# Gate sums with stationary gate weights, and the rest parts of x made tile by tile inside the counting loop

### What does this kernel compute?

```python
# x [1250, 512], 20000 edges (src, dst), sorted by dst
gates = softmax(x @ gate_W + gate_b)                 # [1250, 4]
top_v, top_i = top_k(gates, 2)
deg = segment_sum(ones, dst)
inv_deg = where(deg > 0, 1 / maximum(deg, 1), 0)
def sage_conv(h, W_l, b_l, W_r):
    aggr = segment_sum(h[src], dst) * inv_deg
    return aggr @ W_l + b_l + h @ W_r
...   # 4 experts x 2 layers with relu, the two chosen ones weighted and added
x = layernorm(x + out)
...   # message stage over the edges, then layernorm(x + messages)
```

### What does the change do?

The gate sums are formed the other way round, with the 4 columns of the gate's weights stationary and XT moving, into banks 4 to 6 as four rows of logits. ScalarE copies them to SBUF (GLT, in the space of INV). Behind the counting loop TensorE turns them into the old layout, in bank 7. HL is made one tile at a time at the end of each range of the counting loop. The maximum of the degrees is taken in two parts, and INV is written only when the logits are turned.

```diff
+    GLT = INV[0:NE, :]
 # scalar_program
-        act.sem_inc(window_read, 2)
+        act.sem_inc(window_read, 1)
+        act.wait_ge(logits_ps, 1)
+        for b, (t0, nt) in enumerate(SPANS):
+            nc.scalar.copy(GLT[:, t0 * P:(t0 + nt) * P], ps[0:NE, 4 + b, 0:nt * P]).then_inc(logits_stored, 1)
+        act.wait_ge(logits_stored, len(SPANS))
+        act.sem_inc(window_read, 1)
...
-        act.wait_ge(low_ready, 1)
+        act.wait_ge(low_ready, NT)
 # vector_program
         dve.wait_ge(high_ready, 1)
-        nc.vector.tensor_tensor(HL[:, :, :], X[:, :, :], HH[:, :, :].bitcast(F32), ALU.subtract).then_inc(low_ready, 1)
...
                 dve.reg_add(done, done, 1)
+            nc.vector.tensor_tensor(HL[:, bass.ds(w, 1), :], X[:, bass.ds(w, 1), :], HH[:, bass.ds(w, 1), :].bitcast(F32), ALU.subtract).then_inc(low_ready, 1)
         step(nc.vector.tensor_copy(keep["present"][:, :, :], cnt))
+        dve.wait_ge(degrees_read, NT - 1)
+        step(nc.vector.tensor_reduce(GX[:, 0:1], degf[:, 0:(NT - 1) * P], AX.X, ALU.max))
         dve.wait_ge(degrees_read, NT)
-        step(nc.vector.tensor_reduce(maxdeg[:, :], degf, AX.X, ALU.max))
+        step(nc.vector.tensor_reduce(GX[:, 1:2], degf[:, (NT - 1) * P:], AX.X, ALU.max))
+        step(nc.vector.tensor_tensor(maxdeg[:, :], GX[:, 0:1], GX[:, 1:2], ALU.max))
         nc.vector.tensor_scalar(large[:, :], maxdeg[:, :], EXACT, None, ALU.is_gt).then_inc(large_ready, 1)
+        dve.wait_ge(gate_ps, 1)
         step(nc.vector.tensor_scalar(INV[:, :], degf, 1.0, None, ALU.max))
 # tensor_program
-        for t in range(NT):
+        for b, (t0, nt) in enumerate(SPANS):
             for k in range(KT):
-                mm = nc.tensor.matmul(ps[:, 7, t * NE:(t + 1) * NE], XT[:, k, t * P:(t + 1) * P], GW[:, k, :], start=(k == 0), stop=(k == KT - 1))
-        mm.then_inc(gate_ps, 1)
+                mm = nc.tensor.matmul(ps[0:NE, 4 + b, 0:nt * P], GW[:, k, :], XT[:, k, t0 * P:(t0 + nt) * P], start=(k == 0), stop=(k == KT - 1))
+        mm.then_inc(logits_ps, 1)
...
         pe.sem_inc(built, 1)
+        pe.wait_ge(logits_stored, len(SPANS))
+        for t in range(NT):
+            mm = nc.tensor.transpose(ps[:, 7, t * NE:(t + 1) * NE], GLT[:, t * P:(t + 1) * P], ident[0:NE, 0:NE])
+        mm.then_inc(gate_ps, 1)
         pe.wait_ge(large_ready, 1)
...
-        pe.wait_ge(low_ready, 1)
+        pe.wait_ge(low_ready, NT)
```

More of the change, by code:

```diff
@@ L173, in experts_stage @@
     tr_ps, tr_read = sem("tr_ps"), sem("tr_read")
-    logits_read = sem("logits_read")
+    logits_read, logits_ps, logits_stored = sem("logits_read"), sem("logits_ps"), sem("logits_stored")
     gate_ps, gate_sub, gate_exp = sem("gate_ps"), sem("gate_sub"), sem("gate_exp")
```

### What did one profiled run look like?

How to read it: one execution, slowest core, us unless ns; L and a number is a source line. 1 busy time by engine, 2 the same in 40 slices (tenths; PEclk the granted TensorE clock), 3 DMA queues, 4 the chain that set the end, 5 groups by cost and what they waited for, 6 DMA issues and landing times.

```text
span 1530.7 us, 26641 instructions
## 1 busy us (share of the span) xinstructions
PE 1430.9 (93%) x5972; PEld 787.1 (51%) x5983; DVE 931.0 (61%) x2457; ACT 508.8 (33%) x1039; POOL 407.1 (27%) x331
## 2 busy tenths in 40 slices
PE   7999999999999899999999399999999999999970
PEld 6998784444444566665666134444444444444430
DVE  7998633211100455665766677787786767667787
ACT  3011220000000555555555413234343534544411
POOL 0000005000000234332232464454455335434200
PEclk8999999999999999999999789999999999999995
DMA  4000242222021444333443255455354444443501
GB/s 144 0 0 0 110 158 103 98 64 103 35 89 42 159 122 133 110 121 112 146 136 117 81 148 158 130 153 156 120 155 144 132 117 148 149 125 113 172 1 67
DMA packets 96798, 167.28 MB, mean 109 GB/s; under 512 B 36398, under 2 KB 36649, under 8 KB 96685
## 3 DMA queue, kind: packets, MB, share of 16 engines
q1 hardware_dynamic: 50989, 90.27, 17.5%
q0 software_dynamic: 45696, 75.84, 17.4%
HBM read 139.83 MB, written 26.07 MB: 108 GB/s over the span
## 4 chain that ended last, share of the span: by engine, by line
PE 87%; DVE 3%; DMA 3%; issue 3%; POOL 1%; ACT 1%; DVEq 1%; ACTq 0%; SPq 0%; POOLq 0%
PE ps L1436 38%; PE ps L896 18%; PE ps L946 9%; PE ps L815 7%; PE ps L931 6%; PE ps L836 3%; PE ps L907 2%; DMA AROW<-counts,LIST 2%; DVE ROW L1202 1%; PE ps L797 1%; PE ps L978 1%; PE ps L856 1%; PE ps L816 1%; PE ps L921 1%; POOL X L1110 1%
## 5 line engine op out<-in xcount | busy, mean ns | idle before, releaser
L1436 PE MATMUL ps<-PR,S 125*128 125x512 f32 x1352 | 601.0, 604 | 27.8 <-ACTq L1297 23.1
L1436 PEld LDWEIGHTS ps<-PR,S 125*128 125x128 f32 x1352 | 249.8, 192 | 339.7 <-issue 339.7
L1106 POOL DMA_INDIRECT X<-x_mid,IDX x152 | 258.4, 1700 | 57.9 <-issue 40.5
L1135 DVE TENSOR_TENSOR PR<-X,X 125x256 f32 (+1 forms) x656 | 219.2, 410 | 84.9 <-PE ps L1437 78.3
L1135 DVE TENSOR_TENSOR PR<-X,shared_kept 125x256 f32 x640 | 218.7, 416 | 79.3 <-PE ps L1437 79.3
L687 DVE TENSOR_TENSOR RL<-H,RH 128x512 fp32r<-128x512 f32 x240 | 156.6, 684 | 103.2 <-ACT RH L400 86.5
L946 PE MATMUL ps<-W,shared_kept 128*128 x384 | 178.3, 597 | 1.1 <-ACT shared_kept L419 1.1
L675 DVE TENSOR_TENSOR AG<-ps,BB 128x512 f32<-128x512 f32 x40 | 27.6, 691 | 229.0 <-PE ps L896 229.0
L896 PE MATMUL ps<-W,shared_kept 128*128 128x512 f32 x320 | 142.4, 598 | 0.0
L896 PE MATMUL ps<-W,XT 128*128 128x512 f32 x320 | 140.6, 592 | 0.0
L931 PE MATMUL ps<-RH,ATS 128*128 128x512 f32 x240 | 116.2, 484 | 3.5 <-DVE RL L687 3.4
(11 more groups left out here) (215 smaller groups left out, 1243.5 us busy)
## 6 DMA issues: line engine op xcount, KB each, us to landing
shared_kept<-in_edge_attr SPq DMA_DIRECT2D x10, 2000.0 KB
X<-in_edge_attr SPq DMA_DIRECT2D x9, 2000.0 KB
hidden<-H SPq DMA_DIRECT2D x40, 256.0 KB, 2.0
W<-in_Wl SPq DMA_DIRECT2D x8, 1024.0 KB, 6.0
W<-in_Wr SPq DMA_DIRECT2D x8, 1024.0 KB, 8.6
BB<-in_bl SPq DMA_DIRECT2D x28, 256.0 KB, 4.3
counts<-X SPq DMA_DIRECT2D x10, 640.0 KB, 3.0
ROW<-x_mid SPq DMA_DIRECT2D x1, 2560.0 KB, 9.7
```

The lines of the kernel that those rows point to most:

```text
L1106: nc.gpsimd.indirect_dma_start(out=X1[half][0:EP, j, :], out_offset=None, in_=dram["x_mid"], in_offset=bass.IndirectOffsetOnAxis(ap=IDX[0: ...
L1135: ins = nc.vector.tensor_tensor(PR[c % 2][0:EP, tiles, j * EXT:(j + 1) * EXT], X1[half][0:EP, tiles, bass.ds(off[j], EXT)], X2[half][0:EP, ...
L1436: nc.tensor.matmul(bank, onehot, PR[c % 2][0:EP, j, :], start=False, stop=True, skip_group_check=True)
```

### What were the times without the change?

| what | value |
|---|---|
| time, median of 3 runs | 1533.33 us (1532.11 to 1533.35) |
| profiled execution, its own time | 1532.78 us |
| its span | 1530.7 us |
| TensorE products, busy | 1430.9 us (93%) |
| VectorE, busy | 931.0 us (61%) |
| ScalarE, busy | 508.8 us (33%) |
| GpSimd, busy | 407.1 us (27%) |
| mean granted TensorE clock | 0.965 of full |

### What was expected?

Up to the aggregation the kernel was taken as a relay between TensorE and VectorE, with VectorE pacing the counting. 7.5 us gained at the fifth pair less 2.7 us for pieces left about 4.8 us: 1528.5 us, range 1525 to 1533.

### Did it help?

New time over old: 0.9925, so faster.

The changed kernel takes 1522.84 us (median of four executions, 1518.98 to 1523.59), the kernel before 1533.34 us in the same comparison. The ratio is 0.9925 with a 95% interval of 0.9909 to 0.9941: 10.5 us faster. The forecast was 1528.5 us, so the direction was right and the size less than half of it.

The account below looks back on a forecast made before the run.

Parts of the forecast that it names:

- The price of the new gate products: Gate stage on TensorE: twelve products at 0.44 us per 512 columns, about 4.4 us at full clock, 8.8 at half, 6.5 taken.
- The clock: Gate stage: the granted clock fell from full to half during the old stage, so about 6.5 us was taken for the new.
- The length of the old stage: Old gate stage: TensorE spends 14.10 us on 80 gate products and opens the counting at 31.82 us.
- The ten pieces: Counting loop on VectorE: the subtraction returns in ten pieces of about 0.55 us; 0.3 us at nine changes, 2.7 us given back.
- VectorE's start: Opening of the counting: without the 5.49 us subtraction first, pairs start near 23 us; fifth pair from 34.23 to about 26.8.
- The tail: End of the counting: TensorE's start of the aggregation stays where it is relative to the last pair; counted neutral.
- Passing to the end: After the counting: what is left of the gain, about 4.8 us, passes down the TensorE chain to the end.

### Why was the prediction right in direction and wrong in size?

**Main cause.** The kernel is faster because TensorE's granted clock stays at full through the gate sums and the opening of the counting. With the old products it fell from full to half in every profile taken, between 18 and 21 us; with the new ones it stayed at full through the gate stage in every profile. The executions at large agree. The share of the clock that was not granted, times the span, averages 52.6 us over 25 executions of the kernel before and 42.2 us over the four of the changed one: 10.4 us less, the size of the whole gain of 10.5 us (an estimate, as not all work goes with the clock). Why the clock falls under the old products stays open: with 21 or 51 dense products put among them it fell as well in the profiles, though with 51 the times of four executions in ten suggest that it held.

**Where the gain lies.** In the profiles that came with the measured times the neighbour sums start 5.6 us apart. Kernels cut at the start of the neighbour sums, with all that follows left out, took 177.06 us before and 168.38 us changed, 8.7 us apart. With the gate sums changed and the rest parts left in front the cut kernel took 171.15 us, so in the cut kernels the gate sums are worth 5.9 us and the moved rest parts 2.8 us on top. The whole kernel does not show those 2.8 us: with the rest parts left in front it took 1522.82 us, as much as the changed one, over four executions that spread by 5 us. With the rest parts alone moved and the old gate sums the whole kernel took 1532.91 us, no gain. Gate sums and rest parts form a relay: the later of TensorE and VectorE opens the counting.

**The price of the new gate products** was forecast as 4.4 us at full clock and, with the clock falling, 6.5. It is 8.76 us at full clock. One 512-column f32 product was read as 0.44 us, but it is two records of 0.44 us each. The count of the dense layer's records could have told: 640 for 320 products.

**The clock** was forecast to fall in the new stage too, as it had in the old. Here the mechanism failed: it stayed at 1.00. At full clock the old 80 records, 0.111 us each, would cost 8.9 us, no more than the new ones; the change saves no TensorE work there. What it saves is the stretch at half clock, which goes on into the counting: the first two sets of ten counting products took 1.27 and 1.14 us before, 0.72 after. The two errors partly cancelled: the price was put too low and the clock too low. Together they made the forecast of the stage 2.3 us too short, so they do not explain why the gain came out larger than forecast; the next two steps do.

**The length of the old stage** was taken as 14.1 us, from one profile. This term was too small. When the clock falls differs between executions: the stage took 14.0 and 14.1 us in two profiles of the kernel before, 16.6 us in the one with the rest parts alone moved, 16.54 us in the cut kernel. With the short stage the neighbour sums started at 164.4 us, with the 16.6 us at 167.69, against 158.81 in the changed kernel. So the early part gains 5.6 us over a short stage and close to 9 over a long one.

**The ten pieces** were forecast to give back 2.7 us. This term was charged for nothing: from the fifth pair to the end of the last it is 125.7 us before and 125.3 after. A piece takes 0.68 us, more than the forecast 0.55, but the pieces run in the idle time of the range changes. The mechanism was named in the prediction, but 0.3 us a change was charged for addresses, and none of it showed.

**VectorE's start** was forecast as near 23 us, the fifth pair as 26.8; they are 26.32 and 29.06 us. The rounding of x on ScalarE ended at 23.66 us, and then 2.66 us of register work, which the long subtraction had hidden, came to light. VectorE paces the counting from its first pair: TensorE frees a buffer before it is asked for. So the fifth pair came 5.2 us earlier in place of the 7.5 forecast.

**The tail** was right: 4.47 us between the last pair and the neighbour sums before, 4.44 after. **Passing to the end** was right: delaying the counting of the changed kernel by 6.2 us of dense products made it 6.5 us longer.

**The sum.** The forecast was 7.5 less 2.7, 4.8 us. The profiles give 5.2 at the fifth pair and 0.4 more behind it, 5.6 us; that this is near the forecast is luck, for the two wrong terms offset each other. The longer old stage adds 3.1 us in the cut kernels, 8.7 in all. Of the 10.5 us, 1.8 are not in the early part as timed, and more if the whole kernel before often has the short stage. The 95% interval of the gain, 9 to 14 us, nearly reaches down to 8.7; behind the cut two executions of the kernel before differ by 3.1 us in the second layer, over the stretch in which it turns its 24 blocks of gathered rows. Whether anything systematic lies there is open.

### What carries over to other kernels?

When a stage of small products runs long, look at the granted clock in its windows before counting its instructions: the price at full clock may be the same in both forms and, as here, the clock hold under one of them and fall under the other. Count records against products in the source before one row is used as a price. Where an early stage's length hangs on when the clock falls, one profile is one draw; cut the kernel behind the stage and time that.

### What did the runs show of the hardware?

TensorE was busy without a gap in the old gate stage, with products of four moving columns, when its clock fell from 1.00 to 0.50 (busy 2.00 of 2.00 us in each window), and it was back at 1.00 by 36 us (0.85 from 34 to 36), after some 2 us of the counting's products of 128 columns, which began at 32.6 us. The Trainium skill, TensorE: Matmul & The Clock Gate, section "HAM oscillation — how this bites in real kernels", puts the fall of the clock down to gaps in TensorE's work; by that the old stage would have kept full clock, and no gap stands in the trace of the stage, nor one above 0.46 us in the 6 us ahead of it, so here the measurement decides.

The transposes of x, which are among TensorE's first work, began at half pace. In the kernel before their first eight weight loads took 1.57 us, and from 10.99 us on four took 0.42 us, half as much each:

```profile
9.20 1.57 PEld L789 LDWEIGHTS ps<-ident,X 128*128 128x128 f32 x8 [0.71 <-DMA X<-in_x]
...
10.99 0.42 PEld L789 LDWEIGHTS ps<-ident,X 128*128 128x128 f32 x4 [0.22 <-ACT XT L351]
```

The windows print 1.00 from 0 to 9 us, but the trace holds no record of the clock ahead of 10.7 us, so the pace of the rows decides. The Trainium skill, TensorE: Matmul & The Clock Gate, Part 1, says that throttled is the default state and activity releases it; these rows agree. Its statement that the clock's ratio is binary, measured there on three kernels, agrees with the stretches of 1.00 and 0.50 here.

Unexpected was also that 51 dense products among 40 small ones did not settle the matter one way: ten executions of one kernel split into six near 1551 us and four near 1532 us.
